# Routing work of a mixture of experts moved, piece by piece, into the phase ahead of it

**Profiler page.** The page is one execution under the profiler, slowest core; times in us unless marked ns, Lnnn a source line. Parts: engine busy times, 40 slices in busy tenths (PEclk is TensorE's granted clock), DMA queues, the critical chain, the costliest instruction groups (busy, mean ns, idle before and its releaser), DMA issues.

```text
span 1329.4 us, 36588 instructions
## 1 busy us (share of the span) xinstructions
PE 1169.3 (88%) x12757; PEld 875.0 (66%) x12758; DVE 924.8 (70%) x2485; ACT 853.8 (64%) x2486; POOL 786.9 (59%) x704
## 2 busy tenths in 40 slices
PE   5899898998979999879999999989799958779993
PEld 2677685776755565546667666668498855639983
DVE  7898668987856777688885798868833355474333
ACT  3999858999544555559997699984345534235552
POOL 6788448885563535077872588834477730157773
PEclk8999999999989999989999999999789989779997
DMA  7111100011000000000111001112257640116773
GB/s 218 27 24 26 28 17 10 22 26 26 20 11 3 3 3 3 3 1 18 25 26 33 12 18 25 26 29 77 82 163 226 205 120 0 32 56 198 219 208 114
DMA packets 70225, 79.26 MB, mean 60 GB/s; under 512 B 25190, under 2 KB 50597, under 8 KB 69925
## 3 DMA queue, kind: packets, MB, share of 16 engines
q1 hardware_dynamic: 64421, 65.49, 17.5%
q0 software_dynamic: 5632, 11.55, 3.3%
HBM read 55.52 MB, written 8.91 MB: 48 GB/s over the span
## 4 chain that ended last, share of the span: by engine, by line
PE 58%; DVE 11%; ACT 9%; DMA 7%; POOL 6%; issue 5%; SPq 1%; POOLq 1%; DVEq 0%; ACTq 0%
PE bank L1845 6%; PE bank L912 5%; ACT pB L791 5%; DMA arena<-arena 4%; PE bank L633 3%; PE bank L555 3%; PE bank L596 3%; PE bank L924 3%; PE bank L1511 3%; PE bank L541 3%; PE bank L1859 3%; PE bank L1532 3%; PE bank L547 2%; PE bank L608 2%; PE bank L1543 2%
## 5 line engine op out<-in xcount | busy, mean ns | idle before, releaser
L860 POOL TENSOR_TENSOR rn<-ss,mhalf 128x16 f32<-128x16 f32 x64 | 187.3, 2927 | 6.8
L2105 DVE SCALAR_TENSOR_TENSOR act_b<-bank,vec,gl 128x128 f32<-128x128 f32 x264 | 76.8, 345 | 137.6 <-ACT gl L1929 104.8
L1845 PE MATMUL bank<-arena 128*128 128x128 f32 x1056 | 140.1, 284 | 1.3 <-issue 1.3
L1845 PEld LDWEIGHTS bank<-arena 128*128 128x128 f32 x1056 | 130.4, 198 | 5.2 <-issue 4.0
L791 ACT ACTIVATE pA<-bank,nb,rn 128x128 f32<-128x128 f32 x256 | 113.6, 485 | 3.5 <-DVE nb L722 3.5
L791 ACT ACTIVATE pB<-bank,nb,rn 128x128 f32<-128x128 f32 x256 | 113.4, 477 | 1.7 <-DVE nb L722 1.7
L1929 ACT ACTIVATE gl<-bank,vec 128x128 f32<-128x128 f32 x264 | 77.9, 365 | 52.9 <-PE bank L1845 35.5
L846 POOL TENSOR_TENSOR arena<-arena 128x512 f32<-128x512 f32 x64 | 81.7, 1277 | 45.0 <-DVE nb L722 34.4
L2187 POOL DMA_INDIRECT y_rows<-stg,inv_u x88 | 86.8, 986 | 34.0 <-issue 18.3
L853 POOL TENSOR_TENSOR arena<-arena 128x512 f32<-128x512 f32 x64 | 81.5, 1273 | 43.0 <-DVE arena L685 16.4
L2181 POOL DMA_INDIRECT arena<-u_rows,inv_u x88 | 86.3, 981 | 31.9 <-issue 22.5
(11 more groups left out here) (336 smaller groups left out, 3123.7 us busy)
## 6 DMA issues: line engine op xcount, KB each, us to landing
arena<-in_L_ffn_We SPq DMA_DIRECT2D x88, 384.0 KB
arena<-arena SPq DMA_DIRECT2D x64, 128.0 KB, 2.3
arena<-in_L_ffn_We SPq DMA_DIRECT2D x3, 768.0 KB, 7.2
arena<-U SPq DMA_DIRECT2D x32, 64.0 KB
u_rows<-U SPq DMA_DIRECT2D x2, 1024.0 KB, 5.2
U<-y_rows SPq DMA_DIRECT2D x8, 256.0 KB, 4.2
uT<-y_rows SPq DMA_DIRECT2D x8, 256.0 KB, 5.1
arena<-U SPq DMA_DIRECT2D x32, 63.5 KB
```

The lines of the kernel that those rows point to most:

```text
L860: pool.tensor_tensor(rn[:, q % 4, :, :], ss[:, 1, :].rearrange("p (a h) -> p a h", a=2), mhalf[:, :].rearrange("p (a h) -> p a h", a=2), A ...
L1845: m = pe.matmul(bank[q % 2][:, j * P:(j + 1) * P], we1[q][:, half * HR + j * P:half * HR + (j + 1) * P], xT[:, q, :], start=True, stop=True)
```

**Old kernel.**

- time, median of 3 runs: 1336.4 us (1334.57 to 1338.64)
- the profiled execution: 1331.25 us, its span 1329.4 us
- mean granted TensorE clock: 0.954 of full speed
- busy: PE, DVE, ACT, POOL: 88%, 70%, 64%, 59%
- first routing, first logit sum to the table's first indices: 934.8 to 960.3 us
- second routing, the same: 1163.9 to 1189.3 us

**Reference program.**

```python
x = x + 0.5 * _L0_ffn_ref(_layernorm(x), ...)     # local attention and feed-forward, twice
x = x + _L0_attn_ref(_layernorm(x), ...)
x = x + 0.5 * _L0_ffn_ref(_layernorm(x), ...)
x = x + 0.5 * _L1_ffn_ref(_layernorm(x), ...)     # experts, first time
x = x + _L1_attn_ref(_layernorm(x), ...)          # linear attention
x = x + 0.5 * _L1_ffn_ref(_layernorm(x), ...)     # experts, second time

def _L1_ffn_ref(x, Ws1, bs1, Ws2, bs2, We1, be1, We2, be2, Wr, br):
    xf = x.reshape(-1, 128)
    ys = _geglu(xf @ Ws1 + bs1) @ Ws2 + bs2        # shared expert
    logits = (xf @ Wr + br) / TAU                  # 12 logits per token
    top_val, top_idx = jax.lax.top_k(logits, 2)
    top_w = jax.nn.softmax(top_val, axis=-1)
    onehot = jax.nn.one_hot(top_idx, E)
    w = jnp.einsum('nke,nk->ne', onehot, top_w)
    h = jnp.einsum('nd,edh->enh', xf, We1) + be1[:, None, :]
    yE = jnp.einsum('enh,ehd->end', _geglu(h), We2) + be2[:, None, :]
    yr = jnp.einsum('end,ne->nd', yE, w)
    return ys + yr
```

**Change tried.** The logits' bias and scale, the maxima and the indices are made per sequence, for 6 of the 8 sequences, within the steps of the feed-forward phase on VectorE, and their one-hots on GpSimd; in the linear attention they are made per chunk, one-hots too, for 3 of the 4 chunks, on VectorE. The last four tiles are done at the start of the expert phase. The counts stand one shared product after its start instead of three; the softmax weights (`softmax()`, the operations that stood ahead of the counts) are made after the gather's indices, and their turning and copying stand behind the first gathered tokens' transposes. Four of the eight shared up products stand between and behind the table's matmuls. Events between engines are renumbered accordingly.

```diff
+        PICKED = 6
+        def best_two(dve, ts, seen, read, event):
+            n = ts.stop - ts.start
+            dve.wait_ge(s.r_lg, seen)
+            dve.scalar_tensor_tensor(lg[:, ts, :], RING_LG.rearrange("p (t e) -> p t e", e=E)[:, ts, :], 1.0 / TAU,
+                                     bc(br_row[:, :].unsqueeze(1), [P, n, E]), ALU.mult, ALU.add).then_inc(s.r_read, 1)
+            dve.wait_ge(s.r_read, read)
+            for t in range(ts.start, ts.stop):
+                m = dve.max(top[:, t, :], lg[:, t, :])
+            m.then_inc(s.r_self, 1)
+            dve.wait_ge(s.r_self, event + 1)
+        def best_index(dve, ts, event):
+            for t in range(ts.start, ts.stop):
+                m = dve.max_index(idx[:, t, :], top[:, t, :], lg[:, t, :])
+            m.then_inc(s.r_self, 1)
+            dve.wait_ge(s.r_self, event + 1)
+        def one_hots(dve, ts, event):
+            n = ts.stop - ts.start
+            dve.tensor_copy(idf[:, ts, :], idx[:, ts, 0:2]).then_inc(s.r_self, 1)
+            dve.wait_ge(s.r_self, event + 1)
+            for k in range(2):
+                m = dve.tensor_tensor(oh[k][:, ts, :], bc(iota[:, 0:E].unsqueeze(1), [P, n, E]),
+                                      bc(idf[:, ts, k].unsqueeze(2), [P, n, E]), ALU.is_equal)
+            m.then_inc(s.r_self, 1)
+            dve.wait_ge(s.r_self, event + 2)
+            return dve.tensor_tensor(both[:, ts, :], oh[0][:, ts, :], oh[1][:, ts, :], ALU.add)
...
             def logits(b):
                 pe.wait_ge(s.xT_done, hb + b + 1)
+                if b:
+                    pe.wait_ge(s.r_read, min(b, PICKED))
...
-                if b == NBATCH - 1:
-                    m.then_inc(s.r_lg, 1)
+                m.then_inc(s.r_lg, 1)
@@ ff_dve @@
+            def picked(b):
+                ts = slice(2 * b, 2 * b + 2)
+                if not b:
+                    dve.tensor_scalar(br_row[:, :], br_row[:, :], 1.0 / TAU, None, ALU.mult).then_inc(s.r_self, 1)
+                    dve.wait_ge(s.r_self, 1)
+                best_two(dve, ts, b + 1, b + 1, 1 + 2 * b)
+                best_index(dve, ts, 2 + 2 * b)
             def step(j):
...
                 if l and 0 <= j - 2 < NBATCH:
                     x_normed(j - 2)
+                if pb == 3 and 0 <= j - 4 < PICKED:
+                    picked(j - 4)
@@ ff_pool @@
+            def picked(b):
+                ts = slice(2 * b, 2 * b + 2)
+                pool.wait_ge(s.r_self, 3 + 2 * b)
+                pool.tensor_copy(idf[:, ts, :], idx[:, ts, 0:2]).then_inc(s.p_self, 1)
+                pool.wait_ge(s.p_self, next(p_own))
+                for k in range(2):
+                    for t in range(2 * b, 2 * b + 2):
+                        m = pool.tensor_scalar(oh[k][:, t, :], iota[:, 0:E], idf[:, t, k:k + 1], ones[:, 0:1],
+                                               ALU.is_equal, ALU.mult)
+                m.then_inc(s.p_self, 1)
+                pool.wait_ge(s.p_self, next(p_own))
+                pool.tensor_tensor(both[:, ts, :], oh[0][:, ts, :], oh[1][:, ts, :], ALU.add).then_inc(s.r_pool, 1)
@@ mx_pe @@
             up(0, 0)
+            counts()
             up(0, 1)
             up(1, 0)
-            counts()
             up(1, 1)
-            up(2, 0)
-            up(2, 1)
-            weights_turn()
-            up(3, 0)
-            up(3, 1)
             for m in range(2 * NT):
                 ring(m)
+                if m % 8 == 7:
+                    up(2 + m // 16, m // 8 % 2)
...
             x_turn(0, 0, 0)
             x_turn(0, 0, 1)
+            weights_turn()
             for i in range(OCT):
                 group(i, 0)
@@ mx_dve @@
+            last = slice(NT - CT, NT)
+            best_two(dve, last, LG_SEEN[k0], r_read(k0, PICKED + 1 if not k0 else NCH), taken[0])
             dve.tensor_tensor(rw[:, :, 0], top[:, :, 1], top[:, :, 0], ALU.subtract).then_inc(s.r_m12, 1)
+            best_index(dve, last, taken[0] + 1)
+            one_hots(dve, last, taken[0] + 2).then_inc(s.r_both, 1)
...
-            dve.tensor_copy(inv_u[:, 0, :], inv[:, 3, :]).then_inc(s.r_tab, 1)
+            done_(dve.tensor_copy(inv_u[:, 0, :], inv[:, 3, :]))
+            softmax()
@@ la_dve @@
+            def picked(c):
+                ts, event = slice(c * CT, (c + 1) * CT), R_FF + R_STEPS + 4 * c
+                best_two(dve, ts, NBATCH + c + 1, r_read(1, c + 1), event)
+                best_index(dve, ts, event + 1)
+                one_hots(dve, ts, event + 2).then_inc(s.r_both, 1)
...
+                if i == NCH:
+                    picked(0)
                 if has(i - 1):
                     result(i - 1)
...
                 if has(i - 1):
                     normed(i - 1, 1)
+            picked(1)
+            picked(2)
```

More of the change, by code:

```diff
@@ L53 @@
 x_ps x_T x_gl x_act x_dn x_y gat0 gat1 x_sum passed ld_x2 ld_x3 ld_e0 ld_e1 ld_e2 ld_e3 r_w s_a uT_ready x_up
-r_tab h_ld n_gps n_gate n_kps n_k n_neg n_exp n_kf n_qps n_qf n_vps n_v n_att n_am n_num n_den n_rec n_o
+r_read h_ld n_gps n_gate n_kps n_k n_neg n_exp n_kf n_qps n_qf n_vps n_v n_att n_am n_num n_den n_rec n_o
 n_oT_ps n_oT n_yps gat2 gat3 ld_xr ld_x4 ld_x5 ld_x6 ld_x7 x_psum x_scaled
@@ L886, in act_of, with r_read @@
             return act_b[0:n, c, (b % 2) * SEQ:(b % 2 + 1) * SEQ]
+        PICKED = 6
+        R_FF = 1 + 2 * PICKED
+        R_LA = 4 * (NCH - 1)
+        LG_SEEN = (NBATCH, NBATCH + NCH)
+        def r_read(k0, n):
+            return k0 * (PICKED + 1) + n
+        def best_two(dve, ts, seen, read, event):
[23 more added lines that the diff above has]
+            return dve.tensor_tensor(both[:, ts, :], oh[0][:, ts, :], oh[1][:, ts, :], ALU.add)
         def ff_pe(pe, l, pb):
@@ L1351, in site_pool @@
                 lo1.step(q)
-            for j in range(-2, NBATCH + 1):
+            for j in range(-2, NBATCH + 2):
                 ff1(j)
@@ L1765, in r_pools, with r_base @@
         def r_pools(k0):
-            return k0 * (2 + oh_pool(2 * NT))
+            return PICKED + k0 * (2 + oh_pool(2 * NT))
         def oh_dve(m):
             return m - oh_pool(m)
+        R_TILES, R_PLACES, R_GATHER, R_SCATTER, R_STEPS = 20, 27, 33, 42, 43
+        def r_base(k0):
+            return R_FF + k0 * (R_STEPS + R_LA)
         LD_X = (s.ld_x0, s.ld_x1, s.ld_x2, s.ld_x3, s.ld_x4, s.ld_x5, s.ld_x6, s.ld_x7)
@@ L1811, in counts @@
             def counts():
-                pe.wait_ge(s.r_both, k0 + 1)
+                pe.wait_ge(s.r_both, 1 + k0 * NCH)
+                if not k0:
+                    pe.wait_ge(s.r_pool, PICKED)
                 flat_both = both.rearrange("p t e -> p (t e)")
@@ L1879, in mx_pe @@
             up(0, 0)
+            counts()
             up(0, 1)
             up(1, 0)
-            counts()
             up(1, 1)
-            up(2, 0)
-            up(2, 1)
-            weights_turn()
-            up(3, 0)
-            up(3, 1)
             for m in range(2 * NT):
                 ring(m)
+                if m % 8 == 7:
+                    up(2 + m // 16, m // 8 % 2)
             pe.wait_ge(s.ld_w, 16 * (2 * DEPTH + N_EW))
             pe.wait_ge(s.r_pool, r_pools(k0) + 2)
-            pe.wait_ge(s.r_tab, 2 * k0 + 1)
+            pe.wait_ge(s.r_self, r_base(k0) + R_GATHER)
             x_turn(0, 0, 0)
             x_turn(0, 0, 1)
+            weights_turn()
             for i in range(OCT):
@@ L1941, in mx_act @@
                     hidden(c, g)
-                if c == 2:
-                    act.wait_ge(s.r_wps, k0 + 1)
-                    act.activation(wT[:, :], W_BANK[:, :], ACT.Copy).then_inc(s.r_wT, 1)
             act.wait_ge(s.r_pool, r_pools(k0) + 2)
@@ L1947, in mx_act @@
             x_out(1)
+            act.wait_ge(s.r_wps, k0 + 1)
+            act.activation(wT[:, :], W_BANK[:, :], ACT.Copy).then_inc(s.r_wT, 1)
             for n in range(NXT + 2):
@@ L1954, in mx_act @@
                     x_out(n + 2)
-        R_PLACES = 34
-        R_STEPS = 43
-        R_TILES = 27
         def mx_dve(dve, k0, coef):
             kc, base = k0 * NCH, k0 * NXT
-            taken = [k0 * R_STEPS]
+            taken = [r_base(k0)]
             def done_(m):
@@ L1988, in prefix @@
                 return src
[L1991 to L1999, removed]
-            dve.tensor_tensor(rw[:, :, 0], top[:, :, 1], top[:, :, 0], ALU.subtract).then_inc(s.r_m12, 1)
@@ L2001, in mx_dve @@
[L2001 to L2021, removed]
@@ L2022, in mx_dve @@
-            own()
-            dve.tensor_tensor(wts[:, :, 0:E], wts[:, :, 0:E], wtmp, ALU.add).then_inc(s.r_w, 1)
+            last = slice(NT - CT, NT)
+            best_two(dve, last, LG_SEEN[k0], r_read(k0, PICKED + 1 if not k0 else NCH), taken[0])
+            dve.tensor_tensor(rw[:, :, 0], top[:, :, 1], top[:, :, 0], ALU.subtract).then_inc(s.r_m12, 1)
+            best_index(dve, last, taken[0] + 1)
+            one_hots(dve, last, taken[0] + 2).then_inc(s.r_both, 1)
+            taken[0] += 4
@@ new lines, in mx_dve, with softmax @@
```

(40 more changed lines are left out.)

**Estimate beforehand.** Everything in each expert phase was taken to hang on the counts, up to the inverse table's last matmul. Counts, table, weights, feed-forward and clock summed as -6.8 + 5 + 1 + 2.5 - 1, about +1: 1337.5 us, range 1331 to 1343.

**Effect.** Run time stayed within half a per cent, up by 0.38%.

The changed kernel took 1340.63 us (median of 9 runs, 1338.57 to 1342.68) beside 1335.64 us for the kernel before (10 runs, 1334.01 to 1338.64): ratio 1.0038, 95% interval 1.0027 to 1.0049, so slower by 5 us. Of the experiments' executions, one of the kernel before took 2871 us and one of the kernel with four sequences 3881 us; neither counts in any ratio or median here. The changed kernel's profiled execution took 1337.76 us, with a span of 1335.7 us.

A forecast was written before the change was run, and what follows sets the result against it.

The forecast's parts named there:

- the one that had 0.26: The outcome that the changed kernel is slower than the kernel before, beyond the 0.3% band; chance 0.26.
- Counts earlier: Start of each expert phase: counts read near 939.2 instead of 942.65, saving 3.4 us per phase, 6.8 in both.
- Products in the table: Inverse table: with 5.3 us of shared products inside, 9 to 10.5 us instead of 7.1; about plus 5 in both phases.
- Pieces in the feed-forward phase: VectorE's steps there, without idle time: pieces of about 0.85 us lengthen two steps and the tail once; plus 2.5 us.
- Linear attention, free: Linear attention phase: the same routing work falls into idle time, so no cost was counted.
- Turned weights: Just ahead of the experts' first products: turning the weights, some 0.5 us per phase, now stands there; plus 1 us.
- A warmer clock at the experts: Before the experts: a shorter idle time may leave TensorE's clock higher; minus 1 us or so.

The follow-up runs named there:

- the kernel with four sequences: The changed kernel with 4 sequences routed inside the feed-forward phase in place of 6: 1337.89 us, ratio 1.0021 to the kernel before.

**Why the forecast time came in range, and which of its terms were off.**

The change cost 5 us (1340.63 against 1335.64) because it paid twice for a gain that it did get. The gain: VectorE reads the counts of tokens per expert 2.5 us sooner after the start of the first expert phase and 3.3 us sooner in the second, 5.8 us in all. The first payment: the feed-forward phase, which had no slack on VectorE, became 4.7 us longer. The second: the inverse table, into whose matmuls three shared products had been moved, was read 3.6 and 3.0 us later after its start, 6.7 us in all. With the shared products put back ahead of the table alone, the kernel took 1336.15 us, level with the one before (ratio 1.0000, 0.9978 to 1.0021); with no routing in the feed-forward phase alone, it took 1335.98 us (ratio 1.0016, 0.9995 to 1.0037), 3 us less than the change by the ratios; with both undone it took 1331.22 us, 0.9980 of the kernel before (0.9964 to 0.9996).

**The predicted outcome.** The prediction was 1337.5 us, a loss of about 1 us, with a range of 1331 to 1343. The time lies in the range, and the costs and gains that it named have the signs that it gave them, but the range is 12 us wide, wider than any of its terms. The most likely outcome, within 0.3% of the kernel before, had been given 0.52; the measured 0.38% is in the one that had 0.26, though its interval (0.27 to 0.49%) reaches across the border. Term by term, in the order counts, table, turned weights, feed-forward phase, clock at the experts: predicted -6.8 + 5 + 1 + 2.5 - 1 = about +1, measured in single traces -5.8 + 6.7 + 0.65 + 4.7 - 1.3 = about +4.9. The three largest terms were all off in the same direction.

**Counts earlier, 3.4 us per phase: 2.5 and 3.3.** The first shared product runs at the slow clock, as foreseen, 3.55 us. The prediction let the counts' own two matmuls behind it take what they had taken before, 0.65 us; in the first phase the slow clock still lay over them, and they took 1.3 us (943.56 to 944.84). In the second phase the clock had risen by then, and they took 0.65. That varies from execution to execution: in the five other traces whose second phase puts the counts in the same place, they were read 4.4 to 5.1 us after its start, so 2.5 to 3.2 us sooner than before. VectorE, with only four tiles left, was ready 2.95 us before the counts were: of what the early pieces saved it, most arrived nowhere. With none made early its one-hots were ready 3.3 us later (5.46 us after the start against 2.20), and the counts only 1.3 us later; the other 1.2 of the 2.5 us came from the counts' new place in TensorE's order and from the softmax behind.

**Products in the table, 1.7 to 3.3 us per phase: 3.6 and 3.0.** The prediction let the three products' 5.3 us partly hide in the table's gaps, with perhaps one of them at the slow clock behind TensorE's new idle time. That is what happened, and it was sized too small: the clock was low for more than one product. The moved products leave TensorE 4.3 us idle ahead of the table; the granted clock is still 1.00 in that gap and 0.50 over the first product inside the table (956.18 to 959.90 us). That product takes 3.55 us and the next 2.8, not 1.8. The kernel in which the gap was filled with four matmuls whose results are thrown away shows the cause: clock 1.00 over the table, each product 1.8 to 2.0 us, the table 8.73 us in place of 11.61, and the kernel at 1334.67 us with more work in it. In these traces the slow clock is 5.4 of the 6.7 us, the products' work 1.3. The idle time is not the whole reason for the fall: in the kernel before, with 0.4 us of idle time ahead of its table, the clock fell inside the table too (1.00 up to 953.50, 0.65 from there to 959.20), but only small matmuls stood there, which waited for VectorE and GpSimd anyway. The change put products into a stretch in whose latter half the clock was low already. The Trainium skill, "TensorE: Matmul & The Clock Gate", section "What's actually happening", says that the default state is throttled and that activity releases the throttle. This pair of traces agrees (0.50 over the first product without the added matmuls, 1.00 with them), and shows that added useless work can pay for itself.

**Pieces in the feed-forward phase, 2.5 us: 4.7.** The term that was furthest off. A piece for one sequence (bias, two maxima, two indices) was estimated at 0.85 us, from rows that price only the maxima (1.25 us for 16), and took 0.91. VectorE's two steps grew by 1.1 and 0.5 us and the tail up to the last logits by 1.6, so 3.2 us where 2.5 were predicted. The remaining 1.5 us were missed altogether: GpSimd makes the one-hots, and the phase ends with a barrier of all engines. For the last two sequences it works until 939.7 us, 1.5 us after TensorE's last logits. The prediction named neither GpSimd's one-hots nor the barrier. With four sequences in place of six the barrier opened 0.36 us after the last logits, and the phase was 1.6 us shorter.

**Linear attention, free: confirmed.** Its end took 10.91 us against 10.92. There VectorE had had idle time of 4.05 us ahead of its last sum into x, and with the routing in it the last piece ends at 1168.84, before the barrier opens at 1170.35.

**Turned weights, 0.5 us per phase: 0.45 and 0.2.** From the read table to the first expert's product 7.75 us against 7.30, and 6.59 against 6.39. The turn itself took 0.80 us at the slow clock in the first phase and 0.44 in the second; with the products put back ahead of the table it took 0.85 us in both, and the two stretches were 7.82 and 7.25 us. So this term too follows the clock.

**A warmer clock at the experts, minus 1: -1.3, but not for the reason given.** The shorter idle time did leave the clock higher, over the first gathered tokens' transposes: behind 3.5 to 3.7 us of idle time the first of them took 0.30 us (eight stretches in four kernels), behind 5.2 to 5.3 us it took 0.45 us (six stretches in three kernels). But over the first expert's first products the clock was 0.50 again in the changed kernel (973.10 to 975.65), as before the change. The first expert stretch took 5.51 us against 7.02 in the first phase, and 5.87 against 5.69 in the second. With all products ahead of the table, and so 5.3 us of idle time as before the change, the first phase's took 5.49 too, and with the gap ahead of the table filled and 3.6 us of idle time 6.53. The shorter idle time doesn't explain it. What sets the moment at which the clock rises there stays open; this stretch varied by 1.5 us among seven single executions, so the agreement in size is luck.

**What to carry to other kernels.**

Before work is moved out of a serial stretch into an earlier phase, look for idle time in that phase on every engine that gets a part, and at the barrier behind it: here VectorE's steps had none, and GpSimd, given 1.6 to 1.8 us of small comparisons per sequence, became the last to arrive. When one chain is shortened, see what it will wait for next: VectorE waited 2.95 us for the counts, and of 3.3 us that VectorE was ready sooner only 1.3 arrived. Before TensorE's filler work is moved from ahead of a sparse stretch into it, look at the granted clock there: here it was 0.65 over most of the table already, the moved work left a gap besides, and the first product then cost double just where it was on the path.

**What the runs showed of the hardware.**

GpSimd took 0.41 us for a comparison and multiplication of 128x12 elements with two per-partition operands, and 0.23 us for an addition of 128x24, twice the elements. The operations differ, so how much of the 0.41 us goes by the instruction is not shown. VectorE made the comparisons of 128x48 in 0.20 us each.

The clock didn't fall in the gap but behind it: granted 1.00 over the 4.3 us of idle time, 0.99 over the table's first 0.8 us (954.5 to 955.3), and 0.50, the lower of its two levels, from 955.3 on, while small matmuls (128x44, half precision) and then the first product ran. The gap of 4.28 us in the second expert phase ended alike: 1.00 over it (1179.7 to 1184.0), 0.50 over the table's first matmuls (1184.07 to 1185.00), and a first product of 3.76 us. Without a gap the clock fell inside the table as well: in the kernel before it was 0.99 over 952.04 to 955.30 and 0.50 over 955.30 to 959.20. With all eight products ahead of the table and their end 3.3 us into it, it stayed at 1.00 to the table's end in the first phase (962.00 to 966.86).

VectorE's addition into x took 0.82 us where GpSimd had begun to add a bias 0.2 us earlier (913.01 us in the changed kernel), and 0.42 us in the step in which GpSimd was late with it (919.10 us). Where VectorE began first (929.17 us), it took 0.47 us and GpSimd's addition 0.91 instead of 0.73. No run isolates this, but the sizes fit: the second lengthened step grew by 0.5 us, a piece of 0.91 us less these 0.40.
